# A windowed attention layer on eight cores: the softmax turned by DMA, attention times v in four quadrants, weight staging in nine slots, and a new tail

**Profile.** One profiled execution on the slowest core, in us unless ns is written; L12 is line 12 of the kernel. 1 busy time (PEld: TensorE's weight loads), 2 busy tenths in 40 slices (PEclk: granted clock), 3 DMA queues, 4 the chain that ended last, 5 costly groups with the idle time before them and its releaser, 6 DMA issues.

```text
span 381.5 us, 8727 instructions; the slowest of 8 cores (375.7 to 381.5 us)
## 1 busy us (share of the span) xinstructions
PE 323.8 (85%) x2920; PEld 153.3 (40%) x2920; DVE 236.9 (62%) x380; ACT 209.3 (55%) x387; POOL 112.0 (29%) x105
## 2 busy tenths in 40 slices
PE   0028494999999999999999999999999999999732
...
DVE  2394316654678666777797768585858594846511
ACT  0037553555687667847467383838393839374700
...
PEclk9999698999999999999999999999999999999968
DMA  6996999965602344854673835453657163614131
GB/s 171 236 256 217 210 170 234 221 219 76 146 2 58 68 138 134 190 79 130 149 116 125 126 120 130 90 133 87 135 87 140 29 136 32 126 43 83 57 82 55
DMA packets 63114, 48.04 MB, mean 126 GB/s; under 512 B 55264, under 2 KB 55264, under 8 KB 62560
## 3 DMA queue, kind: packets, MB, share of 16 engines
...
...
## 4 chain that ended last, share of the span: by engine, by line
PE 69%; DMA 14%; DVE 5%; issue 4%; POOL 3%; SPq 2%; ACT 2%; POOLq 0%; DVEq 0%; ACTq 0%
PE P_A L609 62%; DMA stage<-wqkv 9%; PE P_C L658 2%; DMA at_sb<-a_sb 2%; PE P_T L645 2%; DMA gb_sb<-gb 2%; POOL s_bf L324 2%; DVE qkn L368 1%; PE P_C L634 1%; POOL wqkv_sb L315 1%; DVE sumsq L357 1%; DMA xnT<-xnbf 1%; PE P_T L618 1%; SPq L254 1%; POOL x_sb L330 1%
## 5 line engine op out<-in xcount | busy, mean ns | idle before, releaser
L609 PE MATMUL P_A<-wqkv_sb,xnT 128*128 128x512 bf16 x768 | 178.3, 384 | 9.9 <-DVE qkn L368 6.4
L609 PEld LDWEIGHTS P_A<-wqkv_sb,xnT 128*128 128x128 bf16 x768 | 72.7, 99 | 96.1 <-issue 16.1
L324 POOL TENSOR_TENSOR s_bf<-s_bf,g_sb 128x512 bf16<-128x512 bf16 x32 | 37.3, 1167 | 207.3 <-DVE s_bf L422 207.3
L357 DVE TENSOR_REDUCE sumsq<-sq_sb 128x8 f32<-128x512 f32 x64 | 42.6, 679 | 49.9 <-ACT sq_sb L472 49.7
L609 PE MATMUL P_A<-wproj_sb,at_sb 128*128 128x512 bf16 x256 | 60.3, 389 | 7.5 <-DMA at_sb<-a_sb 7.1
L609 PE MATMUL P_A<-wfs_sb,xnT 128*128 128x512 bf16 x256 | 61.7, 392 | 5.0 <-ACT rstd L483 5.0
L368 DVE TENSOR_TENSOR qkn<-P_A,rstd 128x512 bf16<-128x512 f32 x64 | 42.7, 683 | 9.5 <-ACT rstd L483 8.7
L472 ACT ACTIVATE sq_sb<-P_A 128x512 f32<-128x512 f32 x64 | 37.6, 593 | 19.9 <-PE P_A L609 19.5
L490 ACT CAST v_sb<-P_A 128x512 bf16<-128x512 f32 x32 | 18.7, 584 | 41.7 <-PE P_A L609 41.6
L609 PEld LDWEIGHTS P_A<-wproj_sb,at_sb 128*128 128x128 bf16 x256 | 24.7, 100 | 37.9 <-issue 11.2
L609 PEld LDWEIGHTS P_A<-wfs_sb,xnT 128*128 128x128 bf16 x256 | 25.0, 101 | 35.3 <-issue 8.7
...
## 6 DMA issues: line engine op xcount, KB each, us to landing
...
at_sb<-a_sb SPq DMA_TRANSPOSE x16, 3.1
```

The lines of the kernel that those rows point to most:

```text
L324: ins = gpsimd.tensor_tensor(out=s_bf[t % 2][:, c], in0=s_bf[t % 2][:, c], in1=g_sb[t % NG][:, c], op=ALU.mult)
L357: return vector.tensor_reduce(out=sumsq[t % 4][:, i * 8:(i + 1) * 8], in_=sq_sb[slot_sq[(g, t)]][:, :].rearrange("p (h d) -> p h d", d=64) ...
L609: ins = tensor.matmul(out=P_A[bank_a[(n, t)]][:, :], lhsT=src[:, k * 128:(k + 1) * 128], rhs=w[:, k * 512:(k + 1) * 512], start=(k == 0), ...
```

**Timings so far.**

| | before |
|---|---|
| median of three runs (lowest to highest) | 385.43 us (383.73 to 385.5) |
| profiled execution, its own time | 384.79 us |
| its span, slowest core | 381.5 us |
| busy: PE, DVE, ACT, POOL | 323.8, 236.9, 209.3, 112.0 us |

**Computes.**

```python
x = L0_attn_x                                   # (4, 4096, 1024) f32
xn = _layernorm(x)
qkv = (xn in windows of 64 @ W_qkv)             # 16 heads of 64
q, k = layernorm(q), layernorm(k)               # per head, with gamma, beta
attn = softmax(einsum('bqhd,bkhd->bhqk', q * SCALE, k))
s = einsum('bhqk,bkhd->bqhd', attn, v) @ W_proj + b_proj
g = silu(xn @ sign(weight).T)
return x + s * g
```

**Patch.** The exponentials are written in pairs of heads, so that a DMA transpose (`dP`) turns a whole tile, and the copy on ScalarE goes; tile 15 alone keeps the TensorE transposes, now eight of 128x128. Attention times v uses four quadrants; for two of them v has to lie on the other half of the partitions, which two plain DMAs per tile (`dv`) bring into `v2_sb`, and the host reorders v's weight columns to fit. Staging has nine slots: three of its own and six in buffers that attention uses later (kT goes from a ring of four to one of three). Staging begins with x and the gate's weights, so that f comes first on TensorE. At the end, tile 15's attention output is turned by TensorE (`aT`) in place of DMA, its gate and residual run on VectorE, its result is stored in halves, and f0.14, f1.14 and f1.15 are moved behind the last attention steps. All five orders are new.

```diff
-NS = 5
+NOWN = 3
+NS = NOWN + 6
...
 PE_ORDER = """
-xnT.0 q0.0 xnT.2 xnT.1 q0.2 q0.1 xnT.3 f0.0 f0.3 q0.3 q1.1 q1.0 q1.2 v1.0 v1.1 qT.0 q1.3 v1.3 v1.2 qT.2 f0.1 qT.1 f0.2
...
-sc.9 k0.10 k1.10 PT.9 p0.8 p1.8 av.9 v0.10 v1.10 f0.10 f1.10 q0.11 q1.11 sc.10 k0.11 k1.11 PT.10 p0.9 p1.9 av.10 v0.11
...
-v0.14 v1.14 f0.14 f1.14 q0.15 q1.15 sc.14 k0.15 k1.15 PT.14 v0.15 av.14 v1.15 p0.13 p1.13 f0.15 sc.15 f1.15 p0.14
-p1.14 PT.15 av.15 p0.15 p1.15
+xnT.0 xnT.1 xnT.2 f0.1 f0.2 xnT.3 f0.0 f0.3 q0.1 q0.0 q0.3 v0.2 v0.1 v0.0 q0.2 v0.3 q1.1 q1.2 q1.0 q1.3 f1.1 f1.3 qT.0
...
+q0.9 q1.9 sc.8 k0.9 k1.9 p0.7 p1.7 v0.9 av.8 v1.9 f0.9 f1.9 q0.10 q1.10 sc.9 k0.10 k1.10 p0.8 p1.8 v0.10 av.9 v1.10
...
+p0.12 k1.14 sc.13 q0.14 k0.14 k0.15 q0.15 av.13 k1.15 q1.15 v0.14 p0.11 sc.14 v1.14 v0.15 v1.15 sc.15 f0.15 p0.13
+PT.15 av.14 f0.14 av.15 p1.13 aT.15 f1.14 p1.14 p0.14 p0.15 p1.15 f1.15
 """
...
 SP_ORDER = """
-stq.7 stq.1 c.0 stq.9 stq.0 stq.2 x.0 stq.3 x.1 x.2 x.3 stq.5 stf.2 stf.1 stf.5 stf.3 stq.4 stf.0 stq.6 stq.11 stf.4
...
+x.0 stf.0 stf.2 stf.3 x.1 x.2 stq.3 stf.1 c.0 stq.0 x.3 stq.2 stq.1 stq.7 stq.4 stf.4 stq.6 stq.5 stf.7 stq.8 stq.10
...
+y.7 da.8 x.13 dq.10 dP.9 dx.11 dk.10 dv.10 y.8 da.9 x.14 dq.11 dP.10 dx.12 dk.11 dv.11 y.9 da.10 x.15 dx.13 dq.12
...
+dv.14 y.11 dv.15 da.14 y.13 ya.15 y.14 yb.15
 """
...
+        stage = [E(nc.sbuf_tensor(f"stage{i}", [128, 2 * 512], F32))[:, :] for i in range(NOWN)]
+        stage += [b[:, 0:2 * D].bitcast(F32) for b in (kT_all, *pairs.values())]
...
+                elif name == 'dP':
+                    sync.wait_ge(done_s, max(CS[('ex0', t)], CS[('ex1', t)]))
+                    if t >= 2:
+                        sync.wait_ge(done_t, CT[('av', t - 2)])
+                    sync.dma_start_transpose(out=PT_sb[t % 2][:, :].rearrange("p (c j) -> p c j", j=128),
+                                             in_=E_sb[t % 2][:, :]).then_inc(turned_by_dma[name][t % 4], 16)
+                elif name == 'dv':
+                    if t >= 2:
+                        sync.wait_ge(done_t, CT[('av', t - 2)])
+                    sync.wait_ge(done_s, max(CS[('vE0', t)], CS[('vE1', t)]))
+                    sync.dma_start(out=v2_sb[t % 2][0:64, :], in_=v_sb[t % R][64:128, 0:512]).then_inc(v_swapped[t % 2], 16)
+                    sync.dma_start(out=v2_sb[t % 2][64:128, :], in_=v_sb[t % R][0:64, 512:1024]).then_inc(v_swapped[t % 2], 16)
...
             def e_ex(t, h):
...
-                return scalar.activation(out=E_sb[t % 2][:, h * 512:(h + 1) * 512], in_=P_C[:, h * 512:(h + 1) * 512],
+                return scalar.activation(out=E_sb[t % 2][:, :].rearrange("p (c r d) -> p r c d", r=2, d=64)[:, h],
+                                         in_=P_C[:, h * 512:(h + 1) * 512].rearrange("p (c d) -> p c d", d=64),
                                          func=AF.Exp, bias=negM[t % 2][:, h:h + 1], scale=1.0)
...
             def e_av(t):
-                tensor.wait_ge(done_s, CS[('PTe', t)])
+                if ('PTe', t) in CS:
+                    tensor.wait_ge(done_s, CS[('PTe', t)])
+                else:
+                    wait_turned(tensor, 'dP', t)
                 tensor.wait_ge(done_s, max(CS[('vE0', t)], CS[('vE1', t)]))
+                tensor.wait_ge(v_swapped[t % 2], 32 * (t // 2 + 1))
                 free_c(('av', t))
                 for c in range(8):
                     for r in range(2):
                         for w in range(2):
...
+                            if r == w:
+                                v = v_sb[t % R][r * 64:(r + 1) * 64, r * 512 + c * 64:r * 512 + c * 64 + 64]
+                            else:
+                                v = v2_sb[t % 2][r * 64:(r + 1) * 64, c * 64:c * 64 + 64]
+                            f = c * 128 + w * 64
+                            o = r * 512 + c * 64
+                            ins = tensor.matmul(out=P_C[w * 64:(w + 1) * 64, o:o + 64],
+                                                lhsT=PT_sb[t % 2][r * 64:(r + 1) * 64, f:f + 64], rhs=v,
+                                                start=True, stop=True, tile_position=(r * 64, w * 64))
                 return ins
```

More of the change, by code:

```diff
@@ L25 @@
 R = 4
+RK = 3
 NQ = 4
-NS = 5
+NOWN = 3
+NS = NOWN + 6
+RS = 6
 QK = ('q0', 'q1', 'k0', 'k1')
@@ L54 @@
[L54 to L58, removed]
@@ L69 @@
-ex0.15 ex1.15 si1.15 PTe.15
+sg.0 sg.2 sg.3 lnx.1 rsx.1 lnx.2 rsx.2 sg.1 lnx.0 rsx.0 xnTe.0 xnTe.1 xnTe.2 lnx.3 rsx.3 si0.1 si0.2 xnTe.3 si0.0
+si0.3 sq0.1 lq0.1 eq0.1 sq0.3 sq0.0 lq0.3 eq0.3 lq0.0 sg.4 eq0.0 vE0.2 vE0.1 sg.7 vE0.0 sq0.2 vE0.3 lq0.2 eq0.2 sq1.1
+lq1.1 sq1.2 eq1.1 sg.6 lq1.2 sq1.0 eq1.2 sg.5 lq1.0 sq1.3 eq1.0 lq1.3 si1.1 eq1.3 si1.3 si1.0 sk0.3 sk0.0 lk0.3 sk0.2
+ek0.3 lk0.0 ek0.0 sk0.1 lk0.2 ek0.2 lk0.1 ek0.1 si1.2 sk1.1 lnx.4 sk1.3 lk1.1 rsx.4 ek1.1 sk1.0 lk1.3 ek1.3 lk1.0
+sk1.2 kTe.1 ek1.0 lk1.2 lnx.5 vE1.1 ek1.2 rsx.5 ex0.1 ex1.1 vE1.2 kTe.0 vE1.0 xnTe.4 vE1.3 ex0.0 ex1.0 sq1.4 kTe.3
@@ new lines @@
+lq1.4 sq0.4 eq1.4 kTe.2 lq0.4 eq0.4 vE1.4 sk1.4 ex0.2 ex1.2 lk1.4 sk0.4 ek1.4 sq0.5 lk0.4 ek0.4 lq0.5 vE0.4 eq0.5
+si0.4 sk1.5 lk1.5 ex0.3 ex1.3 ek1.5 si1.4 ex1.4 ex0.4 vE0.5 sq1.5 sk0.5 lq1.5 eq1.5 lk0.5 lnx.6 ek0.5 rsx.6 vE1.5
+si1.5 si0.5 ex1.5 ex0.5 vE0.6 sk0.6 lk0.6 ek0.6 sq1.6 lq1.6 sk1.6 eq1.6 lnx.7 rsx.7 lk1.6 ek1.6 vE1.6 si0.6 si1.6
+lnx.8 sq0.6 rsx.8 sq0.7 lq0.6 eq0.6 lq0.7 sq1.7 eq0.7 lq1.7 sk0.7 eq1.7 lk0.7 sk1.7 ek0.7 lk1.7 vE0.7 ek1.7 vE1.7
+ex1.6 ex0.6 si0.7 si1.7 sq0.8 lnx.9 lq0.8 sq1.8 eq0.8 rsx.9 sk0.8 lq1.8 eq1.8 ex0.7 ex1.7 sk1.8 lk0.8 ek0.8 vE0.8
@@ new lines @@
+lk1.8 ek1.8 vE1.8 si0.8 si1.8 lnx.10 sq0.9 rsx.10 sq1.9 lq0.9 eq0.9 ex0.8 lq1.9 eq1.9 sk0.9 ex1.8 sk1.9 lk0.9 ek0.9
+lk1.9 ek1.9 vE0.9 vE1.9 si0.9 si1.9 lnx.11 sq0.10 rsx.11 sq1.10 lq0.10 eq0.10 ex0.9 lq1.10 eq1.10 sk0.10 ex1.9 sk1.10
+lk0.10 ek0.10 lk1.10 ek1.10 vE0.10 vE1.10 si0.10 si1.10 lnx.12 sq0.11 rsx.12 sq1.11 lq0.11 eq0.11 ex0.10 lq1.11 eq1.11
+sk0.11 ex1.10 sk1.11 lk0.11 ek0.11 lk1.11 ek1.11 vE0.11 vE1.11 si0.11 si1.11 lnx.13 sq0.12 rsx.13 sq1.12 lq0.12 eq0.12
+lq1.12 sk0.12 eq1.12 ex0.11 ex1.11 sk1.12 lk0.12 ek0.12 lk1.12 ek1.12 vE0.12 vE1.12 si0.12 si1.12 lnx.14 sq0.13 rsx.14
@@ L70 @@
+sq1.13 lq0.13 eq0.13 ex0.12 ex1.12 sk0.13 lq1.13 eq1.13 lk0.13 ek0.13 vE1.13 sk1.13 lk1.13 ek1.13 sq1.14 vE0.13 lq1.14
+eq1.14 si0.13 si1.13 lnx.15 rsx.15 sk1.14 ex1.13 ex0.13 sq0.14 lk1.14 ek1.14 sk0.14 lq0.14 eq0.14 sk0.15 lk0.14 ek0.14
+lk0.15 sq0.15 ek0.15 lq0.15 eq0.15 sk1.15 sq1.15 lk1.15 ek1.15 lq1.15 vE0.14 eq1.15 ex0.14 ex1.14 vE1.14 vE0.15 vE1.15
+ex1.15 ex0.15 si0.15 PTe.15 si0.14 aTe.15 si1.14 si1.15
 """
 DVE_ORDER = """
-wr.7 wr.1 wr.9 wr.0 wr.2 bn.0 agg.0 wr.3 bn.1 xn.0 bn.2 agg.1 agg.2 bn.3 wr.5 xn.2 xn.1 agg.3 rq0.2 xn.3 rq0.0 wr.4
@@ new lines @@
+mq0.3 mq0.0 wr.6 wr.5 wr.8 rq0.2 wr.10 mq0.2 rq1.1 wr.9 rq1.2 mq1.1 rq1.0 mq1.2 rq1.3 wr.11 mq1.0 qTe.0 wr.12 mq1.3
+qTe.1 wr.15 qTe.2 wr.14 rk0.3 wr.13 rk0.0 rk0.2 mk0.3 mk0.0 rk0.1 mk0.2 bn.4 mk0.1 agg.4 qTe.3 bn.5 rk1.1 rk1.3 mk1.1
+rk1.0 mk1.3 xn.4 rk1.2 agg.5 mk1.0 mx0.1 mx1.1 mk1.2 sm0.1 sm1.1 xn.5 rcp.1 mx0.0 mx1.0 sm0.0 sm1.0 rq1.4 rcp.0 rq0.4
+mq1.4 aE1.0 aE0.0 mq0.4 mx0.2 mx1.2 rk1.4 sm0.2 sm1.2 rk0.4 rcp.2 mk1.4 rq0.5 mk0.4 aE0.1 aE1.1 mq0.5 aE0.2 aE1.2
+sb1.0 kTv.4 qTe.4 sb0.0 rk1.5 sb0.1 mx0.3 mx1.3 sm0.3 sm1.3 mk1.5 rcp.3 mx1.4 sb1.2 mx0.4 sm1.4 sm0.4 aE0.3 sb1.1
@@ new lines @@
+rcp.4 aE1.3 bn.6 rq1.5 rk0.5 agg.6 mq1.5 mk0.5 xn.6 sb1.3 qTe.5 sb0.2 kTv.5 mx1.5 mx0.5 sm1.5 sm0.5 rcp.5 rk0.6 bn.7
+aE0.4 aE1.4 mk0.6 rq1.6 sb0.3 agg.7 aE0.5 rk1.6 aE1.5 mq1.6 mk1.6 xn.7 bn.8 sb1.4 agg.8 sb0.4 kTv.6 sb1.5 sb0.5 rq0.6
+xn.8 rq0.7 mq0.6 rq1.7 mq0.7 rk0.7 mq1.7 rk1.7 mk0.7 qTe.6 mk1.7 mx1.6 mx0.6 qTe.7 sm1.6 sm0.6 bn.9 rcp.6 kTv.7 agg.9
+rq0.8 aE0.6 aE1.6 mq0.8 rq1.8 mx0.7 mx1.7 mq1.8 rk0.8 xn.9 rk1.8 mk0.8 sm0.7 sb0.6 mk1.8 sm1.7 sb1.6 rcp.7 qTe.8 bn.10
+aE0.7 kTv.8 aE1.7 agg.10 rq0.9 mx0.8 rq1.9 mq0.9 mx1.8 mq1.9 rk0.9 xn.10 rk1.9 mk0.9 sb0.7 mk1.9 sm0.8 sb1.7 sm1.8
@@ new lines @@
+qTe.9 rcp.8 bn.11 aE0.8 kTv.9 aE1.8 agg.11 rq0.10 mx0.9 rq1.10 mq0.10 mx1.9 mq1.10 rk0.10 xn.11 rk1.10 mk0.10 sb0.8
+mk1.10 sm0.9 sb1.8 sm1.9 qTe.10 rcp.9 bn.12 aE0.9 kTv.10 aE1.9 agg.12 rq0.11 mx0.10 rq1.11 mq0.11 mx1.10 mq1.11 rk0.11
+xn.12 rk1.11 mk0.11 sb0.9 mk1.11 sm0.10 sb1.9 sm1.10 qTe.11 rcp.10 bn.13 aE0.10 agg.13 kTv.11 aE1.10 rq0.12 xn.13
+rq1.12 mq0.12 mx0.11 mx1.11 mq1.12 rk0.12 sm0.11 rk1.12 mk0.12 sb0.10 mk1.12 sb1.10 sm1.11 qTe.12 rcp.11 bn.14 aE0.11
+aE1.11 kTv.12 agg.14 rq0.13 mx0.12 mx1.12 mq0.13 rq1.13 xn.14 rk0.13 mq1.13 sm0.12 mk0.13 sm1.12 sb1.11 rcp.12 aE0.12
@@ L94 @@
+rk1.13 aE1.12 qTe.13 mk1.13 rq1.14 bn.15 mq1.14 agg.15 kTv.13 sb1.12 xn.15 sb0.12 mx1.13 mx0.13 rk1.14 sm1.13 sm0.13
+rq0.14 rcp.13 mk1.14 rk0.14 mq0.14 rk0.15 mk0.14 aE0.13 rq0.15 mk0.15 aE1.13 mq0.15 rk1.15 kTv.14 rq1.15 mk1.15 qTe.14
+mq1.15 sb0.11 mx0.14 mx1.14 sm0.14 kTv.15 sm1.14 qTe.15 rcp.14 mx1.15 mx0.15 sm1.15 sm0.15 rcp.15 sb0.13 aE1.14 aE0.14
+aE0.15 aE1.15 sb1.13 sb1.14 sb0.14 sb0.15 gm0.15 ga0.15 sb1.15 gm1.15 ga1.15
 """
 POOL_ORDER = """
```

(147 more changed lines are left out.)

129 lines of the change are left out of this document (47 added, 82 removed).

**After the run.** Faster: a run takes 9.8% less time than it did.

The change makes the kernel faster: 347.55 us against 384.74 us, medians of four executions each, a ratio of 0.902 with a 95% interval of 0.897 to 0.907. In some executions, one of the four after with 397.34 us, the cores of a die show a lower granted clock; the medians count these, while the ratios leave them out and go by the kernel before as it ran beside each kernel, so that a difference of medians can be some 2 us off the difference given. The profiled execution after took 347.8 us, its span 346.1 us.

A forecast was written before the change was run, and what follows sets the result against it. TensorE was taken to bound the kernel from about 67 us to 345 us. The terms summed as 385.4 - 9.5 (middle) - 11 (end) - 5 (start) = 360 us; the forecast was 361 us, range 349 to 373.

The forecast's parts named there:

- three mechanisms: Work taken off TensorE in the middle, 9.5 us; waits filled at the end, 11 us; better order of arrival at the start, 5 us.
- The middle: Softmax transposes to DMA, attention times v in four quadrants: about 0.8 us a tile in twelve tiles, 9.5 us in all.
- The tail: At the end, f and p groups fill TensorE's waits, 14.5 us idle in the last 23.5: worth 11 us.
- The start: TensorE idles 6.6 us between 40 and 60 us, DMA engines full; a better order of arrival gains only 5 us.
- The first factor: Gain per tile in the middle: 0.9 us by the rows, a little less with pipelining, so about 0.8 us.
- The second factor: Number of tiles in which the middle's gain counts: the twelve behind the loading.
- the feared loss: DMA transposes delaying one another and x, q, k could stall TensorE 2.5 us a tile: about 392 us; slower 0.06.
- the 5 left: At the end, 5 us left behind the last matmul for the gate, the residual and the store.

**Why the prediction was wrong: right in all three mechanisms, too small in two.**

**The main cause.** The change saved 37.8 us, 384.7 to 347.55 us. Undoing the new middle alone (softmax transposed by DMA, attention times v in four quadrants) cost 16.8 us, undoing the new tail alone 11.0 us; what is left for the start is 10.0 us by difference, uncertain by some 4, and the traces agree: at the 36th of 160 dense groups the kernel after is 9.6 us ahead. The largest part is work taken off TensorE: with the middle undone TensorE was busy 319.1 us in place of 302.9, and idle in sum 43.5 in place of 43.2.

**The middle: the step that failed.** The prediction counted "about 0.8 us in the twelve tiles behind the loading, 9.5 us in all". By the periods it was 0.97 us (19.20 less 18.23) in all sixteen tiles, 15.5 us at most; the run that undid it lost 16.8, which includes a wait of some 0.27 us a tile, for exponentials that are late in its order, that the kernel before did not have. Both factors of the prediction were too small.

The first factor: the prediction's own rows gave 0.9 us a tile, and nothing had to come off for pipelining. Measured from start to start, the transposes had held TensorE for 0.63 us (265.72 to 266.35 in the kernel before), and attention times v went from 0.62 to 0.37, 0.88 us together. The last 0.09 of the 0.97 come from the dense group ahead of a quadrant step (64x64 matmuls). In the kernel after, eight matmuls are followed by the next step after 1.73 us when that is a 128x128 transpose (323.51 to 325.24), and after 1.82 when it is a quadrant step (231.68 to 233.50); one quadrant step fewer gives those 0.09 us back too. This agrees with the Trainium skill, TensorEngine Tiling (Array Packing), section Key Properties, by which a change of the tiling mode drains TensorE.

The second factor: the first four tiles, left out because weights still come in then, counted as well. Their attention steps run from about 90 us on, where TensorE is busy nearly all the time (28.77 of the 30 us from 100 to 130). With the middle undone, the lag behind the kernel after grew from 1.2 us at the 30th dense group to 6.1 at the 50th, the stretch that holds these steps.

**The DMA transposes: the feared loss did not come.** The prediction had a stall of 1 to 2.5 us a tile as its way to a worse time, since the chain from the scores over the exponentials and the DMA was about as long as the five groups before attention times v. That estimate was right, and the loss was missed narrowly: in the steady stretch the scores began at 224.38 us, the transpose landed at 233.01 and was used at 233.50, half a microsecond later. In the whole trace TensorE waited 2.2 us ahead of attention times v, in two places, and 0.7 to 3.0 on the eight cores. Between 224 and 314 us they landed in 3.2 us (median), and those of q, k and x in 3.1 to 3.2 us, no slower than before (3.1 to 3.8); the attention output's took 3.8 us, before 3.6. The DMA share there was 0.54. Put back on TensorE in their cheapest form, eight transposes of 128x128, they cost 11.7 us: 0.80 us a tile, of which 0.45 is work and 0.36 comes from exponentials that are not ready two groups behind the scores.

**The tail: right, the number in part by luck.** The forecast was 11 us and the run that undid it lost 11.0. Before, TensorE waited 6.00 us for the last DMA transpose and then ran 16 matmuls in 5.62 us; in the new order gate and projection groups stand in that place, and 5.0 of the last 32.1 us are idle, nearly all of it behind the last matmul, as forecast. But the prediction's own numbers, 14.5 us idle less the 5 left, give 9.5. Its sum did not name the second gain: the last 16 matmuls took 5.62 us at a granted clock of 0.82, and 32 in the new order take 7.07 at 0.99, which is 2.1 us less for 16.

**The start: right in kind, half in size.** The prediction allowed 5 us, because the same bytes must come in with the DMA engines full; about 10 were gained. Full DMA engines were neither a fixed rate of arrival nor a bound on TensorE: between 40 and 60 us they moved 174 GB/s before at a busy share of 1.00, and 271 after at 0.96. What counts is what can run with the weights that are there. With q's weights and groups first in place of the gate's, the kernel lost 8.6 us, and with five staging slots in place of nine 3.8 us; both together lost 14.8. In this kernel the gate's weights need one ScalarE pass, q's a reduction on VectorE and two steps on GpSimd; which of these made the difference was not tested by itself. And the hole had a second price, left out of the sum: between 40 and 60 us the granted clock was 0.83 before, and 16 matmuls took 6.36 us at 43 us, behind a wait of 5.0 us, against 3.62 us in the steady stretch. With the hole filled the clock was 1.00, which is 2.4 GHz throughout, where before it lay at 1.2 GHz for a part of the stretch. The Trainium skill, TensorE: Matmul & The Clock Gate, section What's actually happening, says that the throttled state is the default and that activity releases it. The rows agree: the clock was 0.83 again in the run with q first, whose TensorE idled 5.8 of these 20 us.

**The sum.** The errors of the middle (15.5 to 16.8 against 9.5) and the start (about 10 against 5) make the 12 to 13 us by which the forecast fell short. What stays open: how the start's 10 us divide between slots, order and clock, since the undone starts were not tuned again, and the start made by undoing both is worse than the kernel before had.
